# Moving x1's transpose from TensorE to VectorE and DRAM in a fused hypergraph and attention kernel

## What was changed

x1 is no longer transposed on TensorE, except for the last two pairs. ScalarE now makes x1 (VectorE did), from a shift that GpSimd works out with two more small operations. VectorE transposes x1 in 32 x 32 blocks into `x1_blocks`; one transfer stores these to DRAM, and four loads bring them back with the blocks in their transposed places, as `x1T`. ScalarE makes `x1T_hi` from that tile, and GpSimd `x1T_lo` (VectorE did). The copy `x1T` of ScalarE falls away. z, values and scores of a pair come two iterations later by number (p-5 in place of p-3), its attention at p-6 in place of p-4, and y is stored at p-6 in place of p-5; sx moves from the end of an iteration to the start of the next. The order of every engine's program, in loop, start and end, is rearranged.

```diff
-    LAG = 5
-    FIRST_AHEAD = 2
-    ATT_BEHIND = 3
+    LAG = 6
+    FIRST_AHEAD = 4
+    ATT_BEHIND = 5
+    BLOCKS, Q = P // 32, 32
...
-        x1_bv = sb("x1_bv", [P, 2, G, D])
-        x1T = sb("x1T", [P, 2, DC, G, C])
+        x1_bv = sb("x1_bv", [P, RING, G, D])
+        x1_blocks = sb("x1_blocks", [P, BLOCKS, DC, G, Q])
+        x1_dram = nc.dram_tensor("x1_dram", [RING, BLOCKS, Q, BLOCKS, G * DC * Q], F32, kind="Internal").ap()
+        x1T = sb("x1T", [P, RING, BLOCKS, DC, G, Q])
...
+        def by_pe(p):
+            return isinstance(p.lap, int) and p.number >= PAIRS - 2
...
+            def store_x1(p):
+                s = p.slot
+                wait(sp, x1_blocked, p.number + 1)
+                sp.dma_start(x1_dram[s].rearrange("a r b e -> (a r) (b e)"),
+                             x1_blocks[:, :, :, :, :].rearrange("p b d g c -> p (b d g c)")).then_inc(x1_stored[s], 16)
+
+            def load_x1T(p):
+                s = p.slot
+                wait(sp, x1_stored[s], p.lap * 16 + 16)
+                for b in range(BLOCKS):
+                    sp.dma_start(x1T[b * Q:(b + 1) * Q, s].rearrange("p a d g c -> p a (d g c)"),
+                                 x1_dram[s].rearrange("a r b e -> r a b e")[:, :, b, :]).then_inc(x1T_landed[s], 16)
...
             def iteration(p):                     # SyncE
+                if p.back(3).exists() and not by_pe(p.back(3)):
+                    store_x1(p.back(3))
                 if p.back(-ADJ_AHEAD).exists():
                     load_adj(p.back(-ADJ_AHEAD))
+                if p.back(3).exists() and not by_pe(p.back(3)):
+                    load_x1T(p.back(3))
                 if p.back(LAG).exists():
                     store_y(p.back(LAG))
                 if p.back(-X_AHEAD).exists():
                     load_x(p.back(-X_AHEAD))
-                if p.back(1).exists():
-                    load_adj_again(p.back(1))
+                if p.back(2).exists():
+                    load_adj_again(p.back(2))
...
             def iteration(p):                     # TensorE
+                sx(p.back(1), 0)
+                sx(p.back(1), 1)
+                z_transposed(p.back(5))
+                values(p.back(5))
+                attention(p.back(6))
+                out2(p.back(3), 0)
+                out2(p.back(3), 1)
+                scores(p.back(5))
+                out1(p.back(1), 0)
+                out1(p.back(1), 1)
+                node_matrix(p)
+                sh(p.back(2), 0)
                 sh(p.back(2), 1)
-                sh(p.back(2), 0)
-                x1_transposed(p.back(3))
-                attention(p.back(4))
-                out2(p.back(2), 1)
-                out1(p.back(1), 1)
-                out1(p.back(1), 0)
-                out2(p.back(2), 0)
-                node_matrix(p)
-                z_transposed(p.back(3))
-                sx(p, 0)
-                sx(p, 1)
-                values(p.back(3))
-                scores(p.back(3))
...
+            def normalise_x1(p):                  # ScalarE
+                if p.exists():
...
+                    wait(act, shift2, p.number + 1)
+                    for g in range(G):
+                        last = act.activation(x1[:, g, :], u[:, g, :], ACT.Identity, scale=ln2_rstd[:, g:g + 1],
+                                              bias=ln2_shift[:, g:g + 1])
+                    last.then_inc(x1_ready, 1)
...
             def iteration(p):                     # ScalarE, after the change
                 normalise_h(p.back(2), 0)
                 normalise_h(p.back(2), 1)
                 split_x1T(p.back(4))
                 copy_s(p)
                 relu(p.back(1), 1)
                 relu(p.back(1), 0)
                 normalise_x1(p.back(3))
                 split_sh(p.back(2), 0)
                 split_sh(p.back(2), 1)
                 split_sx(p)
                 normalise_y(p.back(6))
                 copy_zT(p.back(4))
                 copy_values(p.back(4))
                 exponential(p.back(4))
...
+            def transpose_blocks(p):              # VectorE
+                if p.exists():
+                    wait(dve, x1_stored[p.back(1).slot], p.back(1).lap * 16 + 16)
+                    wait(dve, scores_done, p.back(RING).number + 1)
+                    wait(dve, x1_ready, p.number + 1)
+                    for g in range(G):
+                        last = dve.transpose(x1_blocks[:, :, :, g, :],
+                                             x1[:, g, :].rearrange("p (d b c) -> p b d c", d=DC, b=BLOCKS))
+                    last.then_inc(x1_blocked, 1)
...
             def iteration(p):                     # VectorE, after the change, its second half
                 first_conv(p.back(1), 1)
                 moments(p.back(6), ln3)
                 first_conv(p.back(1), 0)
                 statistics(p.back(1), ln1, 1)
                 statistics(p.back(1), ln1, 0)
                 transpose_blocks(p.back(3))
                 moments_can_start(p.back(1), ln1)
                 split_sh(p.back(2), 0)
                 moments(p.back(1), ln1)
                 split_sx(p)
                 split_sh(p.back(2), 1)
...
+            def split_x1T(p):                     # GpSimd
+                if p.exists():
+                    s = p.slot % 2
...
+                    wait(pool, x1T_hi_ready, p.number + 1)
+                    pool.tensor_tensor(x1T_lo[:, s].rearrange("p d g (a c) -> p (d g) a c", a=BLOCKS), by_feature(x1T[:, p.slot]),
+                                       x1T_hi[:, s].bitcast(F32).rearrange("p d g (a c) -> p (d g) a c", a=BLOCKS),
+                                       ALU.subtract).then_inc(x1T_lo_ready, 1)
...
             def iteration(p):                     # GpSimd, after the change
                 beta_term_scaled(p.back(2))
                 rstd_of_h(p.back(2))
                 first_row(p)
                 degree_term(p.back(1))
                 edge_weights(p)
                 beta_term_biased(p.back(2))
                 weigh(p.back(5))
                 rstd_of_x1(p.back(3))
                 split_x1T(p.back(4))
                 rstd_of_y(p.back(6))
                 add_value_bias(p.back(3))
                 residual(p.back(2))
```

## The program it belongs to

```python
def hconv(x, adj, W, b):            # for each graph
    H  = (adj != 0)
    w  = adj[0, :]                  # first row: the edge weights
    Dn = 1 / (H @ w);  Be = 1 / H.sum(axis=0)
    S  = Dn[:, None] * (H @ (Be[:, None] * H.T))
    return S @ (x @ W.T) + b

h  = layer_norm(relu(hconv(x, adj, W1, b1)), gamma, beta)    # 512 wide
x1 = layernorm(2 * x + hconv(h, adj, W2, b2))                # 256 wide
q, k, v = x1 @ Wq.T + bq, x1 @ Wk.T + bk, x1 @ Wv.T + bv
a  = adj * exp(q @ k.T);  a /= a.sum(axis=-1)
out = layernorm(x1 + x1 + a @ v)
```

## Baseline

| | before |
|---|---|
| median of 3 | 464.73 us (464.70 to 464.82) |
| profiled execution | 464.74 us, span 462.9 us |
| TensorE (PE) busy | 453.1 us, 98% |
| VectorE (DVE) busy | 368.5 us, 80% |
| ScalarE (ACT) busy | 282.6 us, 61% |
| GpSimd (POOL) busy | 304.6 us, 66% |
| chain that ended last | PE 94%, DVE 2%, DMA 2% |
| DMA | 27.91 MB, mean 60 GB/s |
| a 256 KB load of x, a 256 KB store of y, issue to landing | 2.7 us, 2.1 us |
| ScalarE: the copy x1T of a pair; the normalisation of y, two passes | 0.58 us; 1.11 us |

### Its profile

How to read it: one execution, slowest core, us unless ns; L and a number is a source line. 1 busy time by engine, 2 the same in 40 slices (tenths; PEclk the granted TensorE clock), 3 DMA queues, 4 the chain that set the end, 5 groups by cost and what they waited for, 6 DMA issues and landing times.

```text
span 462.9 us, 11865 instructions
## 1 busy us (share of the span) xinstructions
PE 453.1 (98%) x3378; PEld 428.8 (93%) x3378; DVE 368.5 (80%) x1237; ACT 282.6 (61%) x587; POOL 304.6 (66%) x523
## 2 busy tenths in 40 slices
PE   7999999999999999999999999999999999999994
PEld 7889999999999999999999999999999999999993
DVE  3897888777897877788877788877788887787965
ACT  3645655657655666755566755565765565764664
POOL 2475666776766776766686766676766677667654
PEclk9999999999999999999999999999999999999997
DMA  8430012221122221021221012211012211101012
GB/s 251 137 91 3 2 69 68 70 68 32 41 69 71 68 68 49 19 68 68 68 68 57 22 57 68 68 68 68 24 44 68 68 69 58 38 23 35 1 36 91
DMA packets 20191, 27.91 MB, mean 60 GB/s; under 512 B 2496, under 2 KB 11200, under 8 KB 20160
## 3 DMA queue, kind: packets, MB, share of 16 engines
q1 hardware_dynamic: 19872, 27.54, 18.3%
q10 hardware_dynamic: 288, 0.00, 0.0%
HBM read 19.14 MB, written 8.39 MB: 59 GB/s over the span
## 4 chain that ended last, share of the span: by engine, by line
PE 94%; DVE 2%; DMA 2%; SPq 1%; issue 1%; POOL 0%; ACT 0%; POOLq 0%; DVEq 0%; ACTq 0%
PE bank L330 19%; PE bank L331 19%; PE bank L332 19%; PE bank L406 12%; PE bank L466 6%; PE bank L477 6%; PE bank L382 6%; PE bank L430 3%; PE bank L373 3%; DMA b_half<-in_L_gnn_b_dram 2%; DVE ln_stats L907 0%; SPq L276 0%; DVE y_pre L1021 0%; DVE last_stats L1026 0%; SPq L287 0%
## 5 line engine op out<-in xcount | busy, mean ns | idle before, releaser
L654 ACT ACTIVATE h_relu<-h_pre 128x512 f32<-128x512 f32 x64 | 40.4, 632 | 98.2 <-DVE h_pre L938 97.7
L330 PE MATMUL bank<-w2g_hi,sh_hi 128*128 128x256 f32 x256 | 77.1, 301 | 0.5 <-issue 0.5
L1238 POOL TENSOR_TENSOR ln_rstd<-ln_ve,neg_half 128x2 f32<-128x2 f32 x95 | 67.6, 712 | 7.4
L331 PE MATMUL bank<-w2g_lo,sh_hi 128*128 128x256 f32 x256 | 71.7, 280 | 0.0
L332 PE MATMUL bank<-w2g_hi,sh_lo 128*128 128x256 f32 x256 | 71.5, 279 | 0.0
L953 DVE TENSOR_TENSOR sh_lo<-bank,sh_hi 128x512 fp32r<-128x512 f32 x64 | 44.1, 689 | 28.6 <-ACT sh_hi L668 28.6
L406 PE MATMUL bank<-s_mat,h_norm 128*128 128x128 f32 x512 | 63.0, 275 | 0.2 <-ACT h_norm L661 0.2
L1236 POOL TENSOR_TENSOR ln_ve<-ln_mv,eps_row 128x2 f32<-128x2 f32 x63 | 12.9, 206 | 73.5 <-DVE ln_mv L922 73.3
L406 PEld LDWEIGHTS bank<-s_mat,h_norm 128*128 128x128 f32 x512 | 60.0, 192 | 0.9 <-ACT h_norm L661 0.7
L661 ACT ACTIVATE h_norm<-h_relu,ln_shift,ln_rstd 128x512 f32<-128x512 f32 x64 | 48.9, 809 | 9.4 <-DVE ln_shift L946 9.4
L330 PE MATMUL bank<-w1T_hi,sx_hi 128*128 128x512 f32 x128 | 51.4, 401 | 0.0
(11 more groups left out here) (114 smaller groups left out, 1293.4 us busy)
## 6 DMA issues: line engine op xcount, KB each, us to landing
x_in<-in_x_dram SPq DMA_DIRECT2D x32, 256.0 KB, 2.7
out_dram<-y SPq DMA_DIRECT2D x31, 256.0 KB, 2.1
adj_in<-in_adj_dram SPq DMA_DIRECT2D x32, 128.0 KB, 2.7
adjT<-in_adj_dram SPq DMA_DIRECT2D x32, 128.0 KB, 2.5
w1T<-in_L_gnn_W_dram SPq DMA_DIRECT2D x2, 256.0 KB, 3.8
w2T<-in_L_gnn_W_dram SPq DMA_DIRECT2D x1, 512.0 KB, 6.9
wq<-in_L_gnn_Wq_dram SPq DMA_DIRECT2D x1, 258.0 KB, 4.0
wk<-in_L_gnn_Wk_dram SPq DMA_DIRECT2D x1, 258.0 KB, 5.4
```

The costliest lines, as they stand in the source:

```text
L330: pe.matmul(psum, hi, r_hi, start=start, stop=False)
L331: pe.matmul(psum, hi, r_lo, start=False, stop=False)
L1238: pool.tensor_tensor(rstd[:, :], ve[:, :], neg_half[:, :], ALU.pow).then_inc(rstd_done, 1)
```

## On the chip

The kernel now needs 2.3% less time.

| | before | after |
|---|---|---|
| median, one series | 464.72 us (464.36 to 464.82, 4 runs) | 454.03 us (453.83 to 454.32, 4 runs) |
| ratio | | 0.9772, 95% interval 0.9755 to 0.9789 |
| span | 462.9 us | 452.4 us |
| TensorE busy, instructions | 453.1 us, 3,378 | 440.5 us, 3,258 |
| TensorE not busy | 9.8 us | 11.9 us |

A forecast was written before the change was run, and what follows sets the result against it. TensorE, busy throughout the loop, was taken to bound the kernel. 464.7 - 13 (transposes) + 3 (start) + 1 (end) = 455.7 us; the prediction was 455.5 us, range 450 to 464.

The forecast's parts named there:

- What bounds the kernel: In the loop, 62 to 402 us, TensorE is busy for all 340 us at full clock; a pair takes 13.7 us.
- 0.43 us a pair, 13 us in all: On TensorE, four transposes leave 30 of 32 pairs, 0.43 us each, 13 us in all; a pair could take 13.3 us.
- Nothing that is added lies on TensorE's path: Added work falls on other engines, within a pair's pace: DVE at most 11.7 us, POOL 11.1 us.
- The trip through DRAM has time enough: x1's trip, about 2.1 us out and 2.7 us back, has most of an iteration before ACT wants it.
- The new order gives each product enough other work ahead: In the loop, each product needing a split has 2 to 7 us of other products ahead; few stalls expected.
- The ends cost 4 us: Start loses 3 us, with DVE busy and TensorE having less to fill it; end loses 1 us draining one more pair's attention.
- The way to the other side: In-order ACT or POOL reaches a split late, stopping TensorE 0.9 us a pair in the loop: 483 us; slower given 0.15.

## Afterwards

### Why the prediction was right, and which term was off

The main cause of the 10.7 us: the four transposes of x1 left TensorE's stream for 30 of 32 pairs, 0.43 us each, and the new order lets TensorE go on with no stop when they are gone. In the loop a pair went from 13.79 to 13.36 us. With four transposes of a constant put back into the new kernel, and nothing else changed, a pair took 13.80 us and the kernel 467.8 us, against 454.0.

- **What bounds the kernel: right.** It was said that TensorE is busy for all of the loop, so that only what leaves TensorE counts. It is busy for 340 of 340 us before and after. But that figure does not show how soon TensorE would have to wait if its work got less: with three of the four transposes taken out of the old kernel it still read 339.85 of 340 us, while a pair got only 0.13 us shorter of the 0.32 us taken out.
- **0.43 us a pair, 13 us in all: right.** The 0.43 us were read from the starts of the weight loads, at 236.04 and 236.47 us, not from the durations: the four products show as 0.60 us, one alone as 0.27 us, but they overlap. The transposes put back cost 13.8 us. The Trainium skill, "TensorE: Matmul & The Clock Gate", part 4, gives about 275 ns for a 128 x 128 bf16 transpose in one kernel. This trace agrees in the duration, 273 ns for an fp32 one, but in a stream without gaps each holds 0.11 us.
- **Nothing that is added lies on TensorE's path: right.** GpSimd's 11.1 us a pair were 11.0 (279.6 us of 340, times 13.36), ScalarE's load rose from 8.7 to 9.0 us, VectorE's fell from 11.2 to 10.8 where 11.7 was the bound. Moving the low part back to VectorE, which then was busy for 368 us as before the change, gave 454.1 us, the same time. So VectorE's relief is not the cause.
- **The trip through DRAM has time enough: right, with less to spare than "most of an iteration" sounds.** The blocks are ready at 232.15 us, the last load is issued by 236.0 and takes 2.0 us, and ScalarE reads at 240.47, so 2.5 us are left there. Another limit was not named: the load of x waits in SyncE's order behind the trip, and lands 3.5 us before TensorE wants it. With the store made three times in series the kernel took 476.6 us, and what TensorE waited for in the loop was x. The Trainium skill, "DMA: Bandwidth & Descriptors", section "Latency and other measured facts", speaks of a fixed cost of about 2 us; the trace agrees in size, a store of 256 KB and a load of 64 KB both took 2.0 us here, a load of 256 KB 2.8 us.
- **The new order gives each product enough other work ahead: right, and worth more than was said.** It stood beside the sum, as a reason to expect few stalls. But it is a condition of the gain. With three of the four transposes taken from the old order the kernel took 462.3 us against 465.1, 2.8 us less where their slots are 9.4. In the kernel before, GpSimd's pT (the weighted adjacency) was ready 0.27 us ahead of attention and VectorE's sh_lo (a low part) 0.14 us ahead of the second convolution. Both wait for ScalarE work that starts only when TensorE has made the scores, just ahead, so a pair should get shorter by no more than the lesser of these, and it won 0.13 us. With ScalarE's work ahead of sh_lo cut down and pT moved forward in GpSimd's program, it won 0.23 us and the kernel took 458.8 us, the limit now being pT, as far as the trace tells. In the new kernel pT is ready 6.5 us ahead of attention (227.07 us, for a product at 233.57), and sh_lo 1.6 us ahead (232.73, for 234.34). Which part of the rearrangement is needed, the later attention or the order within an iteration, was not run apart.
- **The ends cost 4 us: the term that was off.** TensorE is idle for 11.9 us in place of 9.8, so they cost 2.1 us. In the first 34 us its idle time rose from 3.3 to 4.7 us, 1.4 us more where 3 were forecast; the rest, 0.7 us, came at the end, where 1 was forecast. With the 2.1 us the sum is 464.7 - 12.9 + 2.1 = 453.9 us, and 454.0 was measured. The forecast of 455.5 was 1.5 us too high for this. The start was sized by VectorE's load in the old program, 13.5 of 14 us, and the new program has 11.4 us there.
- **The way to the other side,** a new wait of 0.9 us a pair in the loop, did not come. Even with the trip 4 us longer the kernel took 476.6 us, not the 483 us of that case.

### What to carry to other kernels

Where one engine's stream has no gaps, price what leaves it by the distance of starts, and what is added elsewhere by the load of that engine for each iteration. Then, before counting the whole gain, look at what the removed work was standing in front of: the end of every operand against the start of the product that uses it. Where the chain that makes such an operand starts at a product just ahead in the same iteration, that distance bounds what can be won: here the smallest was 0.14 us and 0.13 us was won, until the chains were made shorter or the order new, though no wait showed in the profile. When a transfer is put into the program of an engine that issues in order, look at the slack of what stands behind it too.

### What was not expected of the hardware

VectorE transposed 128 x 256 fp32 elements in 32 x 32 blocks in 0.42 us, about the time of its other 128 x 256 operations (u 0.48 us, the statistics 0.42 us). So VectorE works 0.8 us a pair, and a store and four loads move the blocks, to spare TensorE 0.43 us, and it pays. The Trainium skill, "VectorE: DVE Perf Modes", section "Rules for kernel authors", advises TensorE for a 128 x 128 transpose where PSUM will do; in this kernel, with TensorE full and VectorE at 80%, the measurement goes the other way: 454.0 us with the blocks from VectorE, 467.8 us with four transposes a pair on TensorE besides. The 16 MB more of DMA traffic, from 60 to 97 GB/s, left no mark on TensorE's 340 us.
